# A two-layer graph network on one core: the second layer counts 200 edge tiles instead of 176, spread over 105 groups of edges instead of 60

## The diff under test

The second layer counts 25 groups (200 tiles) instead of 22 (176 tiles), which makes nine super groups of seven, and the steps for counting and table matmuls are laid over 105 rounds instead of 60. The gathered groups fall from 174 to 171. What hangs on the same constants moves with them: the output tile of nodes 0 to 127 is finished after round 107 instead of 62, the transposes of output tiles get their own bank from round 108 instead of 63, and the sums of gathered tiles rotate over two banks until group 132 instead of 84, then over four. One assertion is loosened.

```diff
     B1, W1N = 4, 16
-    HG1 = 22
+    HG1 = 25
     HT1 = HG1 * KT
...
-    HOT1 = 60
+    HOT1 = 105
     tiles1_by, dense1_by, dense1_at = hot_tables(bins1, supers1, DENSE, KT * (HOT1 + 2), KT * HOT1 - 4, 2,
                                                  (0.66, 1.0, 0.86, 0.22, 1.1, 2.4), 1)
     assert HT1 <= QUARTER and HT1 <= HT and HT1 % NN == 0 and KEYS1 % 4 == 0 and KB <= 512 and R % 4 == 0
-    assert node_at(HT1) + 2 * W1N < P and DENSE == C * NA
+    assert node_at(HT1) + W1N + 8 < P and DENSE == C * NA
```

## The computation

```python
def _L0_gnn_ref(x, edge_index, edge_attr, W1, b1, W2, b2, eps):
    agg = jax.ops.segment_sum(x[src], dst, num_segments=N_NODES)
    h = (1.0 + eps[0]) * x + agg
    h = jax.nn.relu(h @ W1 + b1)
    return h @ W2 + b2

def _L1_gnn_ref(edge_index, x, edge_type, weight, h_bias, loop_weight):
    hx = jnp.einsum('ni,rio->rno', x, weight)          # 8 relations
    msg = hx[edge_type, src]
    agg = jax.ops.segment_sum(msg, dst, num_segments=num_nodes)
    node_repr = agg * ALPHA ** 0.5 + h_bias
    return node_repr + (x @ loop_weight) * (1.0 - ALPHA) ** 0.5

h = jnp.maximum(_layernorm(x), 0.0)
x = x + _L0_gnn_ref(h, edge_index, edge_attr_16, W1, b1, W2, b2, eps)
h = jnp.maximum(_layernorm(x), 0.0)
x = x + _L1_gnn_ref(edge_index, h, edge_type_8, weight, h_bias, loop_weight)
```

## Where the time went without the edit

| | before |
|---|---|
| median of 3 runs | 2882.96 us (2877.62 to 2886.29) |
| profiled execution | 2884.61 us, span 2882.8 us |
| TensorE (PE) busy | 2423.4 us, 84% |
| VectorE (DVE) busy | 1301.3 us, 45% |
| ScalarE (ACT) busy | 1427.3 us, 50% |
| GpSimd (POOL) busy | 2105.9 us, 73% |
| L784, indirect gathers | 2166 of them, 2074.3 us busy, 958 ns each, 717.4 us idle before them, of it 649.7 us "issue" |
| chain that ended last | POOL 34%, PE 13%, issue 12%, everything else 6% |

### Its profile

How to read it: one execution, slowest core, us unless ns; L and a number is a source line. 1 busy time by engine, 2 the same in 40 slices (tenths; PEclk the granted TensorE clock), 3 DMA queues, 4 the chain that set the end, 5 groups by cost and what they waited for, 6 DMA issues and landing times.

```text
span 2882.8 us, 50886 instructions
## 1 busy us (share of the span) xinstructions
PE 2423.4 (84%) x16874; PEld 2207.3 (77%) x16874; DVE 1301.3 (45%) x3284; ACT 1427.3 (50%) x3267; POOL 2105.9 (73%) x2184
## 2 busy tenths in 40 slices
PE   2789999999999986889998998776777778878888
PEld 1568889999999984678877887666666767777777
DVE  7876666666677634532344332111111133333332
ACT  6776655555444325654555544444444444444443
POOL 4577777777777676777777777777777777777774
PEclk8789999999999997999999999888898889989999
DMA  8334444444444446333333334333343444434442
GB/s 248 104 115 116 119 121 126 128 127 122 130 127 123 117 117 212 106 103 107 108 100 107 109 105 117 110 113 111 114 115 114 113 116 116 117 113 118 119 117 79
DMA packets 163609, 345.79 MB, mean 120 GB/s; under 512 B 40011, under 2 KB 93193, under 8 KB 163346
## 3 DMA queue, kind: packets, MB, share of 16 engines
q0 software_dynamic: 104064, 284.04, 34.5%
q1 hardware_dynamic: 58604, 56.08, 6.1%
q10 hardware_dynamic: 678, 2.40, 0.3%
HBM read 315.09 MB, written 27.27 MB: 119 GB/s over the span
## 4 chain that ended last, share of the span: by engine, by line
POOL 34%; PE 13%; issue 12%; DVE 2%; ACT 2%; DMA 1%; DVEq 1%; ACTq 0%
POOL rows L784 34%; PE psum L1797 4%; PE psum L1709 3%; PE psum L1836 3%; PE psum L1672 1%; DVE big L1336 1%; DMA rows<-h_rows,src_idx 1%; ACT big L979 1%; DVEq L1489 0%; ACT onehot L935 0%; DVE big L1498 0%; PE psum L1825 0%; PE psum L1755 0%; DMA rest_rows<-x 0%; ACT onehot L939 0%
## 5 line engine op out<-in xcount | busy, mean ns | idle before, releaser
L784 POOL DMA_INDIRECT rows<-h_rows,src_idx x2166 | 2074.3, 958 | 717.4 <-issue 649.7
L1797 PE MATMUL psum<-onehot,rows 128*128 128x128 f32 x5548 | 846.2, 306 | 295.8 <-DMA rows<-h_rows,src_idx 278.6
L1797 PEld LDWEIGHTS psum<-onehot,rows 128*128 128x128 f32 x5548 | 787.3, 218 | 350.8 <-DMA rows<-h_rows,src_idx 301.7
L1498 DVE TENSOR_TENSOR big<-big,psum 128x256 f32 x792 | 333.5, 421 | 778.1 <-PE psum L1797 652.5
L935 ACT ACTIVATE onehot<-iota_p,typed 128x128 f32<-128x128 f32 x1392 | 425.2, 388 | 469.9 <-PE psum L1797 469.6
L1728 PE MATMUL psum<-onehot,rows 128*128 128x80 f32 x3116 | 455.8, 271 | 25.9 <-DMA rows<-h_rows,src_idx 25.9
L1728 PEld LDWEIGHTS psum<-onehot,rows 128*128 128x128 f32 x3116 | 434.9, 197 | 46.6 <-DMA rows<-h_rows,src_idx 32.0
L1694 PE MATMUL psum<-big 128*128 128x128 f32 x2744 | 415.0, 280 | 8.5 <-DVE big L1319 8.4
L1694 PEld LDWEIGHTS psum<-big 128*128 128x128 f32 x2744 | 396.8, 195 | 22.9 <-DVE big L1319 9.6
L1836 PE MATMUL psum<-store,big 128*128 128x256 f32 x1568 | 346.4, 379 | 0.0
L1836 PEld LDWEIGHTS psum<-store,big 128*128 128x128 f32 x1568 | 297.9, 190 | 40.5
(11 more groups left out here) (174 smaller groups left out, 1559.2 us busy)
## 6 DMA issues: line engine op xcount, KB each, us to landing
rows<-h_rows,src_idx POOLq DMA_INDIRECT x2166
h_rows<-h SPq DMA_DIRECT2D x49, 128.0 KB
rest_rows<-x SPq DMA_DIRECT2D x49, 128.0 KB
w<-rest_rows SPq DMA_DIRECT2D x49, 128.0 KB, 3.0
rows<-in_x_dram SPq DMA_DIRECT2D x12, 512.0 KB, 9.2
h_rows<-big SPq DMA_DIRECT2D x12, 512.0 KB, 5.3
x_in<-in_x_dram SPq DMA_DIRECT2D x48, 128.0 KB
out_dram<-w SPq DMA_DIRECT2D x48, 128.0 KB
```

Of the source, the lines that this page charges most:

```text
L784: pool.indirect_dma_start(out=rows[:, b, k], out_offset=None, in_=table, in_offset=bass.IndirectOffsetOnAxis(ap=of[:, k:k + 1], axis=0),). ...
L1498: nc.vector.tensor_tensor(cols, cols, bank[bin_bank[n]][:, 0:C * P].rearrange("p (r w) -> p r w", r=C * R), ALU.add).then_inc(s_binned, 1)
L1797: mm = nc.tensor.matmul(bank[bin_bank[n]][:, c * P:(c + 1) * P], rows[:, b, k, c * P:(c + 1) * P], onehot[:, seq % 2, k], start=first_one, ...
```

## A guess before measuring

The prediction took GpSimd's issue of gathers to set the second layer's pace. It summed 2883 - 30 + 2, with -10 to +8 for TensorE's waits, and stated 2852 us, range 2838 to 2868.

## On the chip

The kernel now needs 1.1% less time.

The kernel after took 2850.04 us (median; 2848.53 to 2852.97) against 2882.41 us for the kernel before beside it (2877.62 to 2886.29). The ratio is 0.9891, with a 95% interval of 0.9877 to 0.9905: 32 us, 1.1% faster. The profiled execution spans 2846.9 us.

What follows compares the result with a forecast made beforehand.

Steps and rivals of the forecast that it cites:

- 24 gathers fewer in GpSimd's queue: Second layer, where GpSimd's issue of gathers sets the pace: 24 gathers off that path at 1.25 us each save 30 us.
- TensorE keeps up: Second layer: despite 77 us of added busy time TensorE keeps up nearly everywhere, GpSimd waiting 5 to 20 us, against 12.6 before.
- One step of that reasoning: In the 45 rounds after the first 60, counting and tables fill a third of TensorE's time that was idle.
- the way to end slower: TensorE becomes the limit over all 107 rounds as thicker output tiles meet the counting: 2916 us; chance of slower 0.05.
- longer gathers: Counting stretch: gathers take 977 ns against 946; if VectorE's key making causes it, 24 more tiles add 2 us.
- the waits: GpSimd's waits for TensorE in the second layer, entered in the sum as -10 to +8 us.

## Review

### Why the prediction was right, and which term was mis-sized

**The main cause: 24 gathers fewer in GpSimd's queue.** GpSimd issues the second layer's gathers back to back, 0.95 us busy and 0.30 us "issue" each, and this queue sets the time; the prediction took 24 x 1.25 = 30 us off it. With 24 gathers left out of the kernel before and nothing else changed, the time fell by 30 us, to 2851.5 us, as low as the change itself (2850.04 us). So no other engine took over as the limit. The counting that replaces the gathers costs little on the path: those 30 us, and 5 to 6 us from laying the old work over 105 rounds, make 35 to 36, and the change gained 32.

**TensorE keeps up, as predicted, because its work is thinned out.** The prediction reckoned that counting and table work falls from 5.9 to 4.1 us in a round of 10 although 77 us are added, and allowed GpSimd 5 to 20 us of waits. They went from 14.4 to 6.0 us. One step of that reasoning does not hold as it was put: in the 45 added rounds TensorE was 72% busy, so 2.8 us of a round of 10 were idle, and 4.1 us do not fit into them, let alone into a third. They fitted, at least in part, because the busy times of interleaved lines overlap. In the 100 us from 1900 us on, counting and table matmuls now show 39 us of busy time, the gathered matmuls 45 instead of 49, and TensorE as a whole rose only from 72 to 91 us. That TensorE kept up was therefore foretold with less ground than it seemed. The trace shows the levelling: TensorE's busy share fell from 92 to 87% at 1400 us and rose from 72 to 91% at 1900 us, while GpSimd held 79 to 80 gathers in 100 us. The spread alone, with the old 176 tiles, made the kernel 5 to 6 us faster.

**TensorE can become the limit.** The prediction named this as the way to end slower, at 2916 us, for the work as it is now laid over 105 rounds; there it did not happen. With the 200 tiles squeezed into the old 60 rounds it did: the kernel took 2910.4 us, 29 us more than before. GpSimd's waits for TensorE rose from 14.4 to 73.9 us, and 59.5 less 30 is about that 29. That 2910 lies near 2916 is chance, as the two are sums over different arrangements. The same added work is thus worth a loss of 29 us or a gain of 32, by where it is put. An estimate made ahead of the squeezed run allowed 10 to 45 us of lost saving, and it was 59. From 1500 to 1800 us of that run TensorE waited only 0.4 us for gathered rows (30.0 in the kernel after) while GpSimd waited 58.2 us for TensorE: so there was no room left, and added work delayed the gathers. TensorE's busy share did not tell this: it was 93 to 94% where only 61 to 63 gathers went into 100 us, and 94.5% in the kernel after at 2100 us, with 80.

**One term was mis-sized: longer gathers.** The prediction gave 2 us, as 24 key makings more at the old rate of stretching. The mean gather of the second layer went from 1329.3 us / 1387 = 0.958 us to 1312.2 / 1363 = 0.963 us, 4.3 ns more, which is 6 us over 1363 gathers. Of the gathers over 0.97 us, 61 of 62 before and 105 of 106 after met a key making of VectorE. What matters is where the key makings fall more than how many there are: the spread alone, with the number of them unchanged, raised the stretched gathers from 62 to 104. With every key making done twice the mean gather stayed at 970 ns, against 973, in the counting stretch: the overlapping pairs rose from 271 to 564, but those at the places that cost only from 123 to 159. The prediction's rate per key making was therefore the wrong measure.

The Trainium skill, "SBUF — State Buffer", section "Who interferes with whom", says that VectorE in a two-port mode and GpSimd share a pair of ports, which whichever comes first holds for its whole instruction, and that `tensor_scalar` can take such a mode. The trace agrees in part: key makings (a `tensor_scalar`) go with stretched gathers, by up to 0.3 us in the mean and 0.4 us singly, but 139 of the 244 gathers that met one in the kernel after were not stretched at all, so a gather can run alongside for most of its length.

**The sum.** In the two profiled executions the stream of gathers got 33.5 us shorter: 24 gathers less are 23.0 us of busy time and 8.0 of "issue", the waits for TensorE -8.4, the longer gathers +5.9. The medians differ by 32.4 us. The prediction's terms were -30 and +2, with -10 to +8 for the waits: the first was right to 1 us, the waits were inside their bounds, and the longer gathers were put 4 us too small, which the fall of the waits made up for. Its terms do not give its number: 2883 - 30 + 2 is 2855, and 2854 with the middle of the bounds for the waits, so the stated 2852 lies 2 to 3 us below its own sum. That it came within 2 us of the measured 2850.04 is in part luck.

### What to carry to other kernels

When one engine issues transfers back to back, each issue taken away is worth its full period, provided that what replaces it stays off the path. Compute that replaces it is free only if it is laid where the replacing engine has room: read the load by stretch, not the share of the whole span, and do not read it from the busy share alone. Here 94.5% busy went with 61 gathers in 100 us in one arrangement and with 80 in another. The room is in the waits: as long as the replacing engine waits for what the pacing engine delivers (30.0 us in 300 here) there is room, and once it hardly does (0.4 us) the pacing engine starts to wait for it. When more work is added, lengthen the time over which it is laid in the same step; doing only the one half here costs 29 us, and doing only the other wins 5 to 6.

### What the hardware showed that was not expected

A gather is stretched by a key making only at some moments. In the kernel after, at some of the offsets, by the start of the 0.63 us key making relative to the start of the gather (mean length of the gather, number of pairs):

```
-0.6 us  0.946 us (17)      0.0 us  0.946 us (10)      0.4 us  1.144 us (18)
-0.4 us  1.038 us (13)      0.1 us  0.952 us (15)      0.5 us  1.007 us (17)
-0.2 us  1.252 us (24)      0.2 us  0.961 us (12)      0.7 us  0.958 us (10)
-0.1 us  1.156 us (16)      0.3 us  1.050 us (10)      0.8 us  0.953 us (16)
```

A key making that starts 0.1 to 0.4 us before the gather, or 0.3 to 0.5 us into it, costs it 0.06 to 0.3 us in the mean; one that starts with it, and runs through two thirds of it, costs nothing. The same shape, with peaks at -0.2 and 0.4 us, was there in the kernel before. The key makings are held up too: one usually takes 0.62 to 0.63 us, but those that started 0.5 us into a gather took 0.8 us in the mean, in the kernel before (0.82, 17 of them) and after (0.80, 16). It would fit a gather that needs something shared with VectorE at its beginning and again near its end, where the one that comes second is held; no run tested that.

One add of two on-chip tables into one of them (128x2048, two inputs in SBUF) met a gather in each kernel. VectorE and GpSimd, before:

```profile
1218.22 2.29 DVE L1506 TENSOR_TENSOR big<-big 128x2048 f32<-128x2048 f32 x1
```

```profile
1217.11 0.94 POOL L784 DMA_INDIRECT rows<-h_rows,src_idx  x1 [0.30 <-issue]
1218.36 2.97 POOL L784 DMA_INDIRECT rows<-h_rows,src_idx  x1 [0.30 <-issue]
```

That gather lasted 2.97 us and ended 0.82 us after the add did, nearly a gather's whole length, as if it had got only its first 0.1 us done before. The same add met a gather's start once in each of the six kernels. Those gathers began 0.14 to 1.2 us after the add and took 2.97, 2.50 or 1.90 us, and each ended 0.82 us after the add. So it is not only `tensor_scalar` that holds a gather up.
